# A graph-attention kernel: the small operations of two chunks' tails moved from VectorE to GpSimd, and the last adjacency tile loaded in four pieces

## The chip, the cores and the metric

The kernel runs on 1 core of one Trainium2 chip. The metric is the device time of one execution in microseconds; the time shown for a kernel is the median of its runs. One further execution was taken with the hardware profiler, and all rows below are from it.

## What is computed

The input is `x` (4096 x 128, f32), a dense 0/1 matrix `adj` (4096 x 4096, int32) and small weights. The reference, cut to what matters:

```python
h = jnp.maximum(_layernorm(x, axis=-1), 0.0)
logx = logmap0(h, c)                           # arccosh of one column, scaled by the norm of the row
Wx = logx[:, 1:] @ W_gcn
h_in = logmap0(proj(expmap0(concat(0, Wx))))
h = h_in @ W_att
e = h @ a_att[:F_] + (h @ a_att[F_:]).T
att = softmax(where(adj > 0, e, -9e15), axis=1)
h_prime = att @ h                              # 4096 x 4096 by 4096 x 128
emb = proj(elu(h_prime), c)
out = x + expmap0(sigmoid(logmap0(emb, c)), c)
```

The softmax's row term falls out of the ratio, so attention is a product of the 0/1 matrix, with each column weighted by `exp(t)`, and `h`, divided by the same product with a column of ones. Everything after that is the **tail**: per row a norm, a square root, an arccosh, a sigmoid of 127 elements, a second norm, and cosh and sinh of it.

## The kernel before, in words

**Preparation** (to about 40 us) makes `H`, the weights `w_bf` of the columns and `split`, the scaled `H` as two f16 parts, hi and lo.

**The main loop** goes over five chunks of output rows (`CHUNK = [8, 8, 8, 4, 4]` blocks of 128 rows). The 32 MB of the adjacency (64 MB as int32, cast while it is loaded) come as 64 tiles of 128 x 2048, in a ring of 20 slots. Chunks 0 to 2 have 16 tiles each, the fourth and fifth chunk, called 3 and 4, have 8 each. A tile goes through these steps:

- GpSimd issues its load (L526); from the 21st tile on it first waits until VectorE has masked the tile that held the slot.
- VectorE turns it into a weighted mask with `is_gt` and `mult` (L697): two instructions of 128 x 1024 for a tile of chunks 0 to 2, four of 128 x 512 for one of chunks 3 and 4. It raises `masked` once per tile.
- TensorE waits for `masked` and adds eight products (hi and lo) to the sums in PSUM (L963), then raises `mm_done`.

**The tail** of a chunk is cut in stages for VectorE (`tail_vector`, stages 0 to 8), phases for ScalarE (`tail_scalar`, phases 0 to 8) and a transpose on TensorE (`tail_tensor`, L511). In order: phase 0 copies the sums out of PSUM (L461); TensorE transposes; stage 0 divides (L356, L360); phase 1 is the exp of the elu (L466); stage 1 its end (L367, L370); phase 2 the squares of a row (L454; in the last chunk VectorE does half, L339); stage 2 writes the two arguments of the roots (L378, L380); phase 3 is `exp(0.5 ln)`; stage 3 refines the root with a reciprocal and makes `w` (L384 to L398); phase 4 is a log; stage 4 gives `f` (L402); phase 5 is the sigmoid, an exp per block and then a log and an exp over all (L486, L489, L491); phase 6 is again squares (L454); stage 5 gives `ns` (L411); phase 7 `exp(0.5 ln)`; stage 6 the second root (L415 to L421); phase 8 `exp`; stage 7 makes `F` and column 0 (L425 to L434) and the first half of the result rows (L348), stage 8 the second half.

**Order.** Nothing schedules the work: each engine runs its list in order. `AFTER_TILE` says behind which mask tile VectorE runs which (chunk, stage), `SCALAR_ORDER` is ScalarE's list of (chunk, phase). Below, (3, 5) is phase or stage 5 of chunk 3, and tile (4, 6) is the seventh tile of chunk 4, the 63rd of all. VectorE's list between the last tiles is `(4, 4): [(2, 7), (2, 8), (3, 2)], (4, 5): [(3, 3)], (4, 6): [(3, 4)]`, and then behind tile (4, 7) all the rest.

**The end.** SyncE waits until all tiles are masked, then stores each chunk when its `o1` (end of stage 8) is raised (L273), waits for the stores (L274), reads the flag `wide` (L277) and branches: a second, general path, which these inputs do not take, is behind it. The other engines read the same flag behind their own last work.

Of the kernel before, what the change touches and what calls it, by code (L numbers as in the profile page):

```python
# [69 lines left out]
NV, NA = len(V), len(A)  # L70
STAGES = range(9)
# [8 lines left out]
    (3, 1): [(2, 0)], (3, 2): [(2, 1)], (3, 4): [(2, 2)], (3, 5): [(2, 3)], (3, 6): [(2, 4)],  # L80
    (4, 2): [(2, 5), (3, 0)], (4, 3): [(2, 6), (3, 1)], (4, 4): [(2, 7), (2, 8), (3, 2)], (4, 5): [(3, 3)],
    (4, 6): [(3, 4)],
    (4, 7): [(3, 5), (3, 6), (4, 0), (4, 1), (4, 2), (3, 7), (3, 8)] + [(4, stage) for stage in range(3, 9)]}
# [3 lines left out]
SCALAR_ORDER += [(2, phase) for phase in range(6)] + [(3, 0), (2, 6), (2, 7), (3, 1), (2, 8)]  # L87
SCALAR_ORDER += [(3, phase) for phase in range(2, 8)] + [(4, 0), (3, 8)] + [(4, phase) for phase in range(1, 9)]


def build(nc, x, adj_t, weights, out):
# [8 lines left out]
    with ExitStack() as ctx:  # L100
# [3 lines left out]
        def sem(name):  # L104
            return ctx.enter_context(nc.semaphore(name))
# [15 lines left out]
        def prep(width):  # L121
# [108 lines left out]
        masked = sem("masked")  # L230
        mm_done = sem("mm_done")
# [6 lines left out]
        tail_act = [sem(f"tail_act{c}") for c in range(CHUNKS)]  # L238
        tail_mm = [sem(f"tail_mm{c}") for c in range(CHUNKS)]
# [20 lines left out]
        def _(eng):  # L260
# [60 lines left out]
        def tail_vector(eng, stages, n, block0, o, counts, again=False, lean=True):  # L321
# [24 lines left out]
            def result_rows(h):  # L346
# [4 lines left out]
                step(ins)  # L351
# [70 lines left out]
            if 7 in stages:  # L422
# [18 lines left out]
        def tail_scalar(eng, phases, n, o, acc_src, acc_sem, acc_val, counts, lean=True):  # L441
# [32 lines left out]
            if 3 in phases:  # L474
                eng.wait_ge(td, vb + V["one_q"])
# [582 lines left out]
```

## Time and profile before

| | |
|---|---|
| median of 3 runs | 194.81 us (194.78 to 195.14) |
| the profiled execution's own time | 194.61 us |
| its span, first to last instruction | 192.8 us |
| TensorE busy | 148.3 us (77%) |
| VectorE busy | 132.6 us (69%) |
| ScalarE busy | 86.0 us (45%) |
| GpSimd busy | 46.7 us (24%), all but 1 us of it issues of loads |
| DMA, fourth to 34th of 40 slices of the span | 210 to 216 GB/s written |

PE is TensorE, PEld its weight loads, DVE is VectorE, ACT ScalarE, POOL GpSimd, SP SyncE. L697 is line 697 of the kernel. An arrow reads out<-in; "x4" behind a row is a count of instructions. Rows of the chain of waits show the work that the end of the kernel hung on, followed back from the last instruction. Rows of the timeline give start and length in us of a merged run of equal instructions, and in brackets the idle time ahead of it with what ended it.

### The profile page before, as it was taken

The page shows a single profiled execution, that of the slowest core. Times are in us where ns is not written, and L with a number is a line of the kernel's source. Part 1 is how long each engine was busy: PE and PEld are TensorE (multiplying, and loading weights), DVE is VectorE, ACT ScalarE, POOL GpSimd, SP SyncE. Part 2 cuts the span into 40 slices and gives each one's busy share as a digit, 9 for nine tenths or more (in the row PEclk, how much of TensorE's full clock was granted, in tenths as well). Part 3 has the DMA queues.
Part 4 walks back from the last instruction along what each step waited for, and adds up shares of the span by engine and source line. Part 5 has one row for each costly group of instructions (what it writes and reads, how often), then busy time and mean ns, then how long its engine had stood idle before and what let it go on. Part 6 is the DMA issues. An engine that isn't in the chain of part 4 may idle for free.

```text
span 192.8 us, 2658 instructions
## 1 busy us (share of the span) xinstructions
PE 148.3 (77%) x768; PEld 83.4 (43%) x780; DVE 132.6 (69%) x533; ACT 86.0 (45%) x342; POOL 46.7 (24%) x72
## 2 busy tenths in 40 slices
PE   0589995249999999999999999998988786571000
PEld 0478995115565565544444544443433332130000
DVE  0899985689999410599197697468895469927550
ACT  2158996179200000555911356902354943185440
POOL 4594000026887210045226144000000000000000
PEclk9999999657999999999999999999999999996555
DMA  5999999999999999999999999999999999552101
GB/s 146 318 264 210 216 214 213 213 214 212 214 214 213 214 213 216 211 213 215 213 213 213 214 214 213 213 214 213 214 213 212 214 214 211 116 232 94 56 0 56
DMA packets 10672, 38.07 MB, mean 197 GB/s; under 512 B 1184, under 2 KB 1312, under 8 KB 10656
## 3 DMA queue, kind: packets, MB, share of 16 engines
q0 software_dynamic: 9216, 33.56, 86.8%
q1 hardware_dynamic: 1296, 4.19, 5.9%
q10 hardware_dynamic: 144, 0.13, 0.3%
q8 instruction: 6, 0.10, 0.2%
q14 instruction: 10, 0.08, 0.1%
HBM read 69.34 MB, written 2.10 MB: 371 GB/s over the span
## 4 chain that ended last, share of the span: by engine, by line
PE 43%; DMA 25%; DVE 20%; ACT 6%; issue 3%; POOL 0%; DVEq 0%
PE acc L963 31%; DMA raw<-in_adj_t_dram 23%; DVE masks L697 4%; DVE masks L562 3%; PE spare L950 3%; DMA xs<-in_x_dram 2%; DVE z L570 2%; DVE xs L348 2%; PE acc L903 2%; PE Z L912 2%; PE acc L912 2%; PE Z L511 1%; ACT y L486 1%; ACT E L454 1%; DVE y L370 1%
## 5 line engine op out<-in xcount | busy, mean ns | idle before, releaser
L963 PE MATMUL acc<-masks,split 128*128 128x512 bf16 x500 | 116.1, 383 | 9.4 <-DVE masks L697 8.8
L963 PEld LDWEIGHTS acc<-masks,split 128*128 128x128 f16 x512 | 49.9, 101 | 67.4 <-DVE masks L697 12.9
L697 DVE TENSOR_SCALAR masks<-raw,w_bf 128x1024 bf16<-128x1024 bf16 (+1 forms) x160 | 59.3, 428 | 15.6 <-DMA raw<-in_adj_t_dram 12.0
L526 POOL DMA_DIRECT2D raw<-in_adj_t_dram x64 | 45.7, 736 | 72.7 <-DVE masks L697 64.7
L454 ACT ACTIVATE E<-y 128x127 f32<-128x127 f32 x60 | 17.7, 296 | 6.8 <-DVE y L370 6.6
L862 ACT ACTIVATE hmean<-spare 128x1 f32<-128x1 f32 x1 | 0.2, 171 | 27.2 <-PE spare L950 27.2
L486 ACT ACTIVATE y<-y,s_f 128x128 f32<-128x128 f32 x32 | 9.9, 390 | 4.4 <-DVE s_f L402 4.4
L356 DVE RECIPROCAL s_rden<-Z 128x4 f32<-128x4 f32 (+1 forms) x10 | 1.7, 175 | 14.6 <-PE Z L511 14.5
L461 ACT ACTIVATE accS<-acc,hmean 128x512 f32<-128x512 f32 (+1 forms) x10 | 5.4, 595 | 13.6 <-PE acc L963 13.5
L950 PEld LDWEIGHTS spare<-c_gr,H 128*128 128x128 f32 x64 | 10.2, 200 | 2.5 <-issue 0.3
L454 ACT ACTIVATION_READ_ACCUMULATOR E<-y 128x1 f32 x60 | 11.2, 187 | 0.0
L562 DVE BATCH_NORM_STATS2 masks<-xs 128x6 f32<-128x128 f32 x32 | 6.6, 279 | 5.6 <-DMA xs<-in_x_dram 5.6
L718 DVE SCALAR_TENSOR_TENSOR split<-H,c_fg,split 128x127 f16<-128x127 f32 x32 | 9.7, 345 | 0.0
L857 ACT ACTIVATE split<-H,c_fg 128x127 f16<-128x127 f32 x32 | 9.4, 385 | 0.0
L348 DVE SCALAR_TENSOR_TENSOR xs<-y,s_F,xs 128x127 f32<-128x127 f32 x32 | 8.8, 346 | 0.0
L950 PE MATMUL spare<-c_gr,H 128*128 128x1 f32 x64 | 8.4, 235 | 0.0
L466 ACT ACTIVATE E<-y 128x512 f32<-128x512 f32 (+1 forms) x10 | 5.2, 546 | 6.4 <-DVE y L360 6.3
L511 PE MATMUL Z<-ident,accS 128*128 128x128 f32 x32 | 4.9, 283 | 3.0 <-ACT accS L461 3.0
L903 PE MATMUL acc<-masks,split 128*128 128x128 f32 x48 | 7.1, 295 | 0.1
L798 ACT ACTIVATE acc<-acc 128x127 f32<-128x127 f32 x24 | 6.5, 271 | 0.9 <-PE acc L903 0.9
L587 DVE SCALAR_TENSOR_TENSOR masks<-z 128x127 f32<-128x127 f32 x32 | 6.8, 285 | 0.0
L903 PEld LDWEIGHTS acc<-masks,split 128*128 128x128 f32 x48 | 6.6, 213 | 0.2 <-issue 0.2
(130 smaller groups left out, 134.5 us busy)
## 6 DMA issues: line engine op xcount, KB each, us to landing
raw<-in_adj_t_dram POOLq DMA_DIRECT2D x64, 512.0 KB, 33.5
xs<-in_x_dram SPq DMA_DIRECT2D x4, 512.0 KB, 7.3
out_dram<-xs SPq DMA_DIRECT2D x3, 512.0 KB, 3.8
out_dram<-xs SPq DMA_DIRECT2D x2, 256.0 KB, 2.5
masks<-in_weights_dram ACTq DMA_DIRECT2D x1, 128.5 KB, 4.9
```

The lines of the kernel that those rows point to most:

```text
L348: ins = eng.scalar_tensor_tensor(out=rows[:, b, 1:D], in0=sigo[:, b, 1:D], scalar=s["F"][:, b:b + 1], in1=rows[:, b, 1:D], op0=ALU.mult, o ...
L454: ins = eng.activation(sqo[:, b, 1:D], source[:, b, 1:D], ACT.Square, accum_out=s[sums][:, b:b + 1])
L486: ins = eng.activation(yo[:, b, :], yo[:, b, :], ACT.Exp, scale=s["f"][:, b:b + 1])
L526: eng.dma_start(raw[:, tile % SLOTS, :], adj_t[tile]).then_inc(raw_in[tile % SLOTS], 16)
L562: step(eng.bn_stats(stats[:, b, :], xs[:, b, :]))
L697: ins = eng.tensor_scalar(out=by_block(masks, tile % MASKS, c_i)[:, j, :], in0=by_block(raw, tile % SLOTS, c_i)[:, j, :], scalar1=0.0, sca ...
L718: ins = eng.scalar_tensor_tensor(out=lo[:, b, 1:D], in0=H[:, b, 1:D], scalar=c["fg"][:, b:b + 1], in1=hi[:, b, 1:D], op0=ALU.mult, op1=ALU ...
L857: ins = eng.activation(hi[:, b, 1:D], H[:, b, 1:D], ACT.Copy, scale=c["fg"][:, b:b + 1])
L903: ins = nc.tensor.matmul(zw_ring[u % 3][:, b * P:(b + 1) * P], zT[:, u * QB + b, :], wg, start=True, stop=True)
L912: ins = nc.tensor.matmul(tp_ring[u % 4][:, b * P:(b + 1) * P], zT[:, u * QB + b, :], wga, start=True, stop=True)
L950: ins = nc.tensor.matmul(spare[:, 0:1], H[:, b, :], col["gr"][:, b:b + 1], start=(b == 0), stop=(b == NB - 1))
L963: ins = nc.tensor.matmul(sums[c_i][:, I], part[:, b, :], m[:, I], start=(part is hi and b == 0), stop=(part is lo and b == NB - 1))
```

## The change

1. **Tails of chunks 2 and 3.** A new function `tail_pooled` runs on GpSimd behind its last load, first for chunk 2, then for chunk 3. It has the 24 small operations of each tail that stages 2 to 7 had on VectorE as 20 (128 x 8 or 128 x 4 elements, or twice that). ScalarE waits for `tail_pool` in their place. VectorE keeps stages 0, 1 and the result rows; its stages 7 and 8 wait for `F` of GpSimd and step `tail_dve` over the gap. Chunks 0, 1 and 4 are computed as before.
2. **Roots.** In these two tails ScalarE gives the reciprocal root, `exp(-0.5 ln)`, and GpSimd one Newton step by multiplications. `1/exp` is a second exp on ScalarE (`ren`).
3. **Order.** `AFTER_TILE` and `SCALAR_ORDER` are rewritten for chunks 2 to 4.
4. **The last tile** is loaded by four DMAs of 128 KB (1 KB in each partition) with a semaphore each, and masked piece by piece. In chunk 4 TensorE waits for `block_masked`, one step per mask instruction, in place of `masked`.
5. **The flag.** SyncE reads `wide` before it waits for the stores.

The diff, cut to its core:

```diff
 AFTER_TILE |= {
-    (3, 1): [(2, 0)], (3, 2): [(2, 1)], (3, 4): [(2, 2)], (3, 5): [(2, 3)], (3, 6): [(2, 4)],
-    (4, 2): [(2, 5), (3, 0)], (4, 3): [(2, 6), (3, 1)], (4, 4): [(2, 7), (2, 8), (3, 2)], (4, 5): [(3, 3)],
...
+    (3, 1): [(2, 0)], (3, 2): [(2, 1)], (4, 1): [(3, 0)], (4, 2): [(3, 1)], (4, 4): [(2, 7)], (4, 5): [(2, 8)],
+    (4, 7): [(4, 0), (4, 1), (4, 2), (4, 3), (4, 4), (3, 7), (3, 8), (4, 5), (4, 6), (4, 7), (4, 8)]}
...
-            eng.wait_ge(masked, TILES)
+            eng.wait_ge(block_masked, NB)
             for c in range(CHUNKS):
                 eng.wait_ge(tail_dve[c], V["o1"])
+                if c in POOLED:
+                    eng.wait_ge(tail_pool[c], G["col0"])
                 B = slice(FIRST[c], FIRST[c] + CHUNK[c])
                 eng.dma_start(out_blocks[:, B, :], xs[:, B, :]).then_inc(stored, 16)
-            eng.wait_ge(stored, 16 * CHUNKS)
-
             eng.wait_ge(wide_done, 1)
             go = eng.value_load(wide[0:1, 0:1], min_val=0, max_val=1)
+            eng.wait_ge(stored, 16 * CHUNKS)
...
-            if 7 in stages:
+            if 7 in stages and pooled is not None:
+
+                eng.wait_ge(pooled, G["F"])
+                result_rows(0, V["o0"] - V["q1"])
+            elif 7 in stages:
...
+        def tail_pooled(eng, n, block0, o, ta, tp):
...
+            eng.wait_ge(ta, A["q0"])
+            step(eng.tensor_scalar(out=spo[:, 0, :], in0=s["q"], scalar1=NORM2_MIN, scalar2=ROOT_SCALE,
+                                   op0=ALU.max, op1=ALU.mult))
+            step(eng.tensor_scalar(out=spo[:, 1, :], in0=s["q"], scalar1=1.0, scalar2=None, op0=ALU.add))
+
+            eng.wait_ge(ta, A["exp1"])
+            own("one_q")
+            step(eng.tensor_tensor(sp_ro, spo, sp_eo, op=ALU.mult))
+            own("prod")
+            step(eng.tensor_tensor(sp_no, sp_ro, sp_eo, op=ALU.mult))
+            own("near")
+            step(eng.tensor_scalar(out=sp_fo, in0=sp_no, scalar1=-0.5, scalar2=1.5, op0=ALU.mult, op1=ALU.add))
+            own("fix")
+            step(eng.tensor_tensor(sp_so, sp_ro, sp_fo, op=ALU.mult))
+            step(eng.tensor_tensor(s["ryn"], sp_eo[:, 0, :], sp_fo[:, 0, :], op=ALU.mult))
+            own("root")
+            step(eng.tensor_scalar(out=s["u"], in0=sp_so[:, 1, :], scalar1=-1.0, scalar2=EPS, op0=ALU.add, op1=ALU.max))
...
+            own("m")
+            step(eng.tensor_tensor(s["w"], s["u"], s["m"], op=ALU.add))
+            step(eng.tensor_scalar(out=s["nry"], in0=s["ryn"], scalar1=-0.5 / HALF_ROOT, scalar2=None, op0=ALU.mult))
+
+            eng.wait_ge(ta, A["ln_w"])
+            own("nry")
+            step(eng.tensor_tensor(s["f"], s["acosh"], s["nry"], op=ALU.mult))
...
+            eng.wait_ge(ta, EXP_M)
+            step(eng.tensor_tensor(s["hsum"], s["en"], s["ren"], op=ALU.add))
+            own("hsum")
+            step(eng.tensor_scalar(out=s["half"], in0=s["hsum"], scalar1=0.5, scalar2=None, op0=ALU.mult))
+            step(eng.tensor_tensor(s["diff"], s["en"], s["ren"], op=ALU.subtract))
+            own("diff")
+            step(eng.tensor_tensor(s["F"], s["diff"], s["rn_s"], op=ALU.mult))
+            step(eng.tensor_tensor(rows[:, :, 0], s["half"], rows[:, :, 0], op=ALU.add))
...
-                eng.wait_ge(td, vb + V["root2"])
-                step(eng.activation(s["en"], s["root2"], ACT.Exp, scale=HALF_ROOT))
+                columns("root2")
+                step(eng.activation(s["en"], s["root2"], ACT.Exp, scale=exp_scale))
+                if pooled is not None:
+                    step(eng.activation(s["ren"], s["root2"], ACT.Exp, scale=-exp_scale))
...
-            for tile in range(SLOTS, TILES):
+            for tile in range(SLOTS, TILES - 1):
                 eng.wait_ge(masked, tile - SLOTS + 1)
                 load(tile)
+
+
+            last = TILES - 1
+            eng.wait_ge(masked, last - SLOTS + 1)
+            for j in range(PER[-1]):
+                part = slice(j * CHUNK[-1] * P, (j + 1) * CHUNK[-1] * P)
+                eng.dma_start(raw[:, last % SLOTS, part], adj_t[last][:, part]).then_inc(piece_in[j], 16)
+            for c in POOLED:
+                tail_pooled(eng, CHUNK[c], FIRST[c], OFFSET[c], tail_act[c], tail_pool[c])
...
                 for j in range(PER[c_i]):
                     b = k * PER[c_i] + j
+                    if tile == TILES - 1:
+                        eng.wait_ge(piece_in[j], 16)
...
+                    if c_i == CHUNKS - 1:
+
+                        ins.then_inc(block_masked, 1)
...
                     for j in range(PER[c_i]):
+                        if c_i == CHUNKS - 1:
+                            eng.wait_ge(block_masked, k * PER[c_i] + j + 1)
                         for part in (hi, lo):
                             ins = part_products(c_i, k, part, j)
                     ins.then_inc(mm_done, 1)
```

What the order does to the engines, at three places. First VectorE between the masks (L697 before, L807 now) of tile (4, 4) and those of tile (4, 6). Before:

```order
L697 TENSOR_SCALAR masks<-raw,w_bf 128x512 [waits mm_done,raw_in0]
L425 RECIPROCAL s_ren<-s_en 128x8 [waits tail_act2]
L427 TENSOR_TENSOR s_hsum<-s_en,s_ren 128x8 [waits tail_dve2]
L428 TENSOR_TENSOR s_diff<-s_en,s_ren 128x8
L430 SCALAR_TENSOR_TENSOR s_F<-s_diff,s_rn 128x8 [waits tail_dve2]
L434 SCALAR_TENSOR_TENSOR xs<-s_hsum,xs 128x8
L348 SCALAR_TENSOR_TENSOR xs<-y,s_F,xs 128x127 [waits tail_dve2]
L348 SCALAR_TENSOR_TENSOR xs<-y,s_F,xs 128x127 x7
L378 TENSOR_SCALAR sp<-s_q 128x4 [waits tail_dve3,tail_act3]
L380 TENSOR_SCALAR sp<-s_q 128x4
L697 TENSOR_SCALAR masks<-raw,w_bf 128x512 [waits mm_done,raw_in1]
L384 RECIPROCAL sp_r<-sp_e 128x2x4 [waits tail_act3]
```

Now:

```order
L807 TENSOR_SCALAR masks<-raw,w_bf 128x512 [waits mm_done,raw_in0]
L365 SCALAR_TENSOR_TENSOR xs<-y,s_F,xs 128x127 [waits tail_pool2]
L365 SCALAR_TENSOR_TENSOR xs<-y,s_F,xs 128x127 x3
L807 TENSOR_SCALAR masks<-raw,w_bf 128x512 [waits mm_done,raw_in1]
L365 SCALAR_TENSOR_TENSOR xs<-y,s_F,xs 128x127 x4
L807 TENSOR_SCALAR masks<-raw,w_bf 128x512 [waits mm_done,raw_in2]
```

The small operations are gone from between the masks, and the eight result rows of chunk 2 stand in two groups, the first of which waits for GpSimd. Second, ScalarE from the log for `w` of chunk 3 on (L481 before, L577 now). Before:

```order
L481 ACTIVATE s_acosh<-s_w 128x4 [waits tail_dve3]
L486 ACTIVATE y<-y,s_f 128x128 [waits tail_dve3]
L489 ACTIVATE y<-y 128x512 [waits tail_act3]
L491 ACTIVATE y<-y 128x512 [waits tail_act3]
L454 ACTIVATE E,s_ssq<-y 128x127 [waits tail_act3]
L497 ACTIVATE s_ln<-s_ns 128x4 [waits tail_dve3]
L499 ACTIVATE s_e<-s_ln 128x4 [waits tail_act3]
L461 ACTIVATE accS<-acc,hmean 128x256 [waits mm_done]
```

Now:

```order
L577 ACTIVATE s_acosh<-s_w 128x4 [waits tail_pool3]
L582 ACTIVATE y<-y,s_f 128x128 [waits tail_pool3]
L585 ACTIVATE y<-y 128x512 [waits tail_act3]
L587 ACTIVATE y<-y 128x512 [waits tail_act3]
L557 ACTIVATE accS<-acc,hmean 128x256 [waits mm_done]
L550 ACTIVATE E,s_ssq<-y 128x127 [waits tail_act3]
L562 ACTIVATE E<-y 128x256 [waits tail_dve4] x2
L593 ACTIVATE s_ln<-s_ns 128x4 [waits tail_pool3]
```

The copy of chunk 4's sums stands ahead of chunk 3's second squares, still behind its sigmoid. Third, GpSimd, whose list ended with the loads, from the end of chunk 2's tail to `w` of chunk 3:

```order
L519 TENSOR_TENSOR s_hsum<-s_en,s_ren 128x8 [waits tail_act2]
L524 TENSOR_TENSOR s_F<-s_diff,s_rn_s 128x8 [waits tail_pool2]
L525 TENSOR_TENSOR xs<-s_half,xs 128x8
L476 TENSOR_SCALAR sp<-s_q 128x4 [waits tail_act3]
L482 TENSOR_TENSOR sp_r<-sp,sp_e 128x2x4 [waits tail_pool3,tail_act3]
L484 TENSOR_TENSOR sp_near<-sp_r,sp_e 128x2x4 [waits tail_pool3]
L486 TENSOR_SCALAR sp_fix<-sp_near 128x2x4 [waits tail_pool3]
L488 TENSOR_TENSOR sp_s<-sp_r,sp_fix 128x2x4 [waits tail_pool3]
L495 TENSOR_TENSOR s_w<-s_u,s_m 128x4 [waits tail_pool3]
```

Chunk 3's arithmetic cannot begin before chunk 2's is complete, and nearly every instruction waits for the one before it.

## Rows read from the trace of the kernel before

**Rows 1.** The page's head and two lines of its 40 slices: clock, bytes.

```profile
span 192.8 us, 2658 instructions
...
PEclk9999999657999999999999999999999999996555
...
GB/s 146 318 264 210 216 214 213 213 214 212 214 214 213 214 213 216 211 213 215 213 213 213 214 214 213 213 214 213 214 213 212 214 214 211 116 232 94 56 0 56
```

**Rows 2.** View of L526 alone, the issues of tiles (4, 5) and (4, 7).

```profile
L526 POOL DMA_DIRECT2D raw<-in_adj_t_dram x1: 692/692/692, 117.8 to 117.8; - x1
DMA to landing us min/median/max: 45.5/45.5/45.5
...
L526 POOL DMA_DIRECT2D raw<-in_adj_t_dram x1: 530/530/530, 119.7 to 119.7; - x1
DMA to landing us min/median/max: 48.5/48.5/48.5
```

**Rows 3.** Timeline, last four mask tiles, rows of chunk 2, last products.

```profile
161.51 1.14 DVE L697 TENSOR_SCALAR masks<-raw,w_bf 128x512 bf16<-128x512 bf16 x4
163.27 2.18 DVE L348 SCALAR_TENSOR_TENSOR xs<-y,s_F,xs 128x127 f32<-128x127 f32 x8
165.51 1.14 DVE L697 TENSOR_SCALAR masks<-raw,w_bf 128x512 bf16<-128x512 bf16 x4
168.73 1.13 DVE L697 TENSOR_SCALAR masks<-raw,w_bf 128x512 bf16<-128x512 bf16 x4
169.67 2.75 PE L963 MATMUL acc<-masks,split 128*128 128x512 bf16 x12
```

**Rows 4.** The chain of waits, ScalarE from chunk 3's `f` to chunk 4's sums.

```profile
168.74 0.08 DVE s_f L402
168.85 1.29 ACT y L486 x4
170.16 0.64 ACT y L489
...
171.48 1.28 ACT E L454 x8
```

**Rows 5.** Timeline, chunk 4's sums copied, then its first root on VectorE.

```profile
173.41 0.82 ACT L461 ACTIVATE accS<-acc,hmean 128x256 f32<-128x256 f32 x2
178.08 0.21 ACT L476 ACTIVATE sp_e<-sp 128x8 f32<-128x8 f32 x1 [0.86 <-DVE sp L380]
178.32 0.21 ACT L478 ACTIVATE sp_e<-sp_e 128x8 f32<-128x8 f32 x1
178.23 0.18 DVE L425 RECIPROCAL s_ren<-s_en 128x4 f32<-128x4 f32 x1 [0.18 <-issue]
179.96 0.20 DVE L384 RECIPROCAL sp_r<-sp_e 128x8 f32<-128x8 f32 x1
```

**Rows 6.** Timeline of GpSimd at its start: all its arithmetic.

```profile
0.76 0.20 POOL L517 MEMSET ident<- 128x128 f32 x1 [0.29 <-POOLq L1048]
1.20 0.28 POOL L519 TENSOR_SCALAR_AFFINE_SELECT ident<-ident 128x128 f32<-128x128 f32 x1 [0.24 <-POOL ident L517]
1.44 0.20 POOL L521 MEMSET masks<- 1x128 f32 x1
1.58 0.20 POOL L522 MEMSET masks<- 1x128 f32 x1
```

**Rows 7.** A run of masks on VectorE, and L526's issue under it.

```profile
101.50 3.25 DVE L697 TENSOR_SCALAR masks<-raw,w_bf 128x1024 bf16<-128x1024 bf16 x8
...
L526 POOL DMA_DIRECT2D raw<-in_adj_t_dram x1: 2200/2200/2200, 102.7 to 102.7; - x1
```

**Rows 8.** Timeline, then view of L277: last store, then the flag's read.

```profile
188.29 0.34 SPq L273 DMA_DIRECT2D out_dram<-xs  x1
...
L277 SPq TENSOR_LOAD <-wide x1: 466/466/466, 191.2 to 191.2; - x1
L277 SPq FUSED_REGOPS  x1: 181/181/181, 191.7 to 191.7; - x1
```

More of the change, by code:

```diff
@@ L70 @@
 NV, NA = len(V), len(A)
+POOLED = (2, 3)
+EXP_M = A["exp_n"] + 1
+G = {n: i + 1 for i, n in enumerate(
+    ["lift", "one_q", "prod", "near", "fix", "root", "ryn", "u", "m", "w", "nry", "f", "ns", "prod2", "near2", "fix2",
+     "root2", "rn", "rn_s", "hsum", "half", "diff", "F", "col0"])}
 STAGES = range(9)
@@ L79 @@
 AFTER_TILE |= {
[L80 to L83 removed]
+    (3, 1): [(2, 0)], (3, 2): [(2, 1)], (4, 1): [(3, 0)], (4, 2): [(3, 1)], (4, 4): [(2, 7)], (4, 5): [(2, 8)],
+    (4, 7): [(4, 0), (4, 1), (4, 2), (4, 3), (4, 4), (3, 7), (3, 8), (4, 5), (4, 6), (4, 7), (4, 8)]}
 SCALAR_ORDER = [(c, phase) for c in range(2) for phase in PHASES]
[L87 to L88 removed]
+SCALAR_ORDER += [(2, phase) for phase in range(6)] + [(3, 0), (2, 6), (3, 1), (2, 7), (3, 2), (2, 8)]
+SCALAR_ORDER += [(3, 3), (3, 4), (3, 5), (4, 0), (3, 6), (4, 1), (3, 7), (4, 2), (3, 8)]
+SCALAR_ORDER += [(4, phase) for phase in range(3, 9)]
 def build(nc, x, adj_t, weights, out):
@@ L230, in build @@
         masked = sem("masked")
+        block_masked = sem("block_masked")
+        piece_in = [sem(f"piece_in{j}") for j in range(PER[-1])]
         mm_done = sem("mm_done")
@@ L238, in build @@
         tail_act = [sem(f"tail_act{c}") for c in range(CHUNKS)]
+        tail_pool = [sem(f"tail_pool{c}") if c in POOLED else None for c in range(CHUNKS)]
         tail_mm = [sem(f"tail_mm{c}") for c in range(CHUNKS)]
@@ L344, in tail_vector, with result_rows @@
             rows = xs[:, bass.ds(block0, n), :]
-            def result_rows(h):
+            def result_rows(h, steps=1):
                 for b in halves_of[h]:
@@ L350, in result_rows @@
                                                    op0=ALU.mult, op1=ALU.add)
-                step(ins)
+                step(ins, steps)
             if 0 in stages:
@@ L442, in tail_scalar @@
+        def tail_scalar(eng, phases, n, o, acc_src, acc_sem, acc_val, counts, lean=True, pooled=None):
             td, ta, tm, vb, ab, mb = counts
@@ L447, in tail_scalar, with columns @@
             halves_of = [range(h * n // 2, (h + 1) * n // 2) for h in range(2)]
+            root_scale = 0.5 if pooled is None else -0.5
+            exp_scale = HALF_ROOT if pooled is None else 2.0 * HALF_ROOT
             def step(ins, steps=1):
                 ins.then_inc(ta, steps)
+            def columns(name):
+                if pooled is None:
+                    eng.wait_ge(td, vb + V[name])
+                else:
+                    eng.wait_ge(pooled, G[name])
             def square_sums(source, sums, blocks):
@@ L691, in mask_tile @@
                 tile = TILE0[c_i] + k
-                eng.wait_ge(raw_in[tile % SLOTS], 16 * (tile // SLOTS + 1))
+                if tile < TILES - 1:
+                    eng.wait_ge(raw_in[tile % SLOTS], 16 * (tile // SLOTS + 1))
                 if tile >= MASKS:
```

55 lines of the change are left out of this document (42 added, 13 removed).

## The prediction

> **What bounds the kernel now.** I began with the page. Its DMA line stays at 210 to 216 GB/s from the fourth slice to the 34th, about 14 to 164 us of a span of 192.8 [rows 1]: until then the stream of adjacency tiles sets the time, and nothing in this change touches its rate. Then I asked when the stream ends. The load of tile (4, 5) is issued at 117.8 and lands 45.5 us later, at 163.3; that of the last tile, (4, 7), is issued at 119.7 and lands at 168.2 [rows 2]; tiles are 2.45 us apart, so (4, 4) landed near 160.8 and (4, 6) at 165.7. So 24.6 us of the span lie behind the last byte, and the change can only work there.
>
> Third, the timeline of that stretch. VectorE masks (4, 4) at 161.51, 0.7 us after landing, and (4, 5) at 165.51, which is 2.2 us after landing: between them stand the small operations and eight result rows of chunk 2, 2.18 us [rows 3]. It has nearly caught up at (4, 7), 168.73, but TensorE has not: its last twelve products run from 169.67 to 172.42 [rows 3].
>
> Fourth, the chain of waits. Where chunk 4's tail begins, the chain does not come from TensorE but from ScalarE, which has been in one unbroken run since it got `f` of chunk 3: exps from 168.85, a log, an exp, then squares from 171.48 [rows 4], two small roots, and at 173.41 at last the copy of chunk 4's sums [rows 5]. That is 1.0 us after the last product. From there a serial tail follows: ScalarE gives chunk 4's first root at 178.32 + 0.21 = 178.53, but VectorE takes it only at 179.96, since chunk 3's last stage and result rows, from 178.23, stand in front [rows 5]. The last store is issued at 188.29, the flag is read from 191.2 [rows 8].
>
> **The price of an operation on GpSimd.** This decides everything, and the trace has no such operation. What it has: two memsets that wait for nothing start 0.14 us apart (1.44 and 1.58), a memset of the whole identity takes 0.20, and the select that waits for it starts 0.24 after its end, 0.44 from start to start [rows 6]. For an operation that depends on the one before it I so have bounds of 0.14, as if the wait were free, and 0.44. I take 0.30: the memset's 0.20, which is for 128 elements where these have 4 to 16, but with inputs to read, and half of the hand-over of 0.24, because the select's includes settings that come only with it. A free one costs 0.14.
>
> Beside this GpSimd can be shut out. Eight masks run on VectorE from 101.50 to 104.75, and the load issue that began at 102.7 took 2.20 us in place of the 0.53 that others take [rows 7, 2]: it ended at 104.87, 0.12 us behind the whole run. A run of masks thus blocks GpSimd to its end. Whether a run of result rows blocks it too, the trace does not tell.
>
> **Term A, when chunk 4's sums are copied (173.41 now).** There are two limits, and the later one counts.
>
> TensorE. Tile (4, 6) lands at 165.7, its first mask is out 0.3 later, and sixteen products of 0.23 (2.75 / 12, [rows 3]) end at 166.0 + 3.7 = 169.7. The last piece lands by 168.2; with its mask and two products it needs 0.8, so it is in at 169.0 and has 0.7 us of slack. The smaller packets of the four pieces may cost between nothing and half a microsecond, both inside that slack; I take nothing. The three further load issues (0.53 each) come when GpSimd has nothing else to do, more than 20 us ahead of its first arithmetic. So the copy can begin at 169.8, which is 3.6 us early.
>
> ScalarE. The copy stands behind phase 5 of chunk 3, which takes 171.48 - 168.85 = 2.63 us from `f` [rows 4]. To meet 169.8, `f` must be there by 167.2. GpSimd starts on the end of chunk 2's tail near 160.0: chunk 3's second elu stage is now behind tile (4, 2) instead of (4, 3), so ScalarE's squares end near 159.4 and its two exps for chunk 2 near 159.9. From there to `f` GpSimd has 16 operations in a row, 10 that wait for the one before or for ScalarE and 6 free ones: 3.0 + 0.8, plus 0.8 for ScalarE's log, exp and log (0.21 each, [rows 5]) and hand-overs. That is 4.6 us, `f` at 164.6, and with 0.44 it is 166.0: in time, if GpSimd were left alone. It is not. From 160.8 on VectorE masks four tiles at 1.14 us; three runs lie in the way, 3.4 us, which takes `f` to 168.0, into the fourth run, so 168.4, and the copy to 171.0. If the two groups of result rows (2 x 1.1 us, [rows 3]) block as well, VectorE is one nearly unbroken run from 162.3 to 168.0, `f` is at 170.3 and the copy at 172.9. The ends of this term are 3.6 and, with 0.44 an operation and all blocked, -1.6. Between 2.4 and 0.5 I take **1.7**: rows with their start-to-start of 0.26 us leave GpSimd some openings, as I read it, but the piece of trace that would tell is missing.
>
> What waits for this on VectorE's side: stage (2, 7) now waits for `F` of GpSimd, and the masks of (4, 5) to (4, 7) are queued behind it. `F` comes near 162.3, the masks of (4, 4) are out at 162.0, and (4, 5) lands at 163.3. So 0.3 us of waiting costs nothing; each microsecond of `F` beyond 162.6 would push all masks that are left.
>
> **Term B, between the copy and chunk 4's first root on VectorE.** The 1.8 us of chunk 3's last stage leave the gap between 178.53 and 179.96: 1.38 us come back, as the rows move under phase 5 of chunk 4, where VectorE idles for 2.6 us. In exchange ScalarE now has more between the copy and that root: 1.2 us of squares, and phase (3, 8) of 0.45 us, which waits for four dependent operations of GpSimd. At 0.30 each they end 4.4 us behind the copy, and (4, 3) begins at 5.1 instead of 178.08 - 173.41 = 4.67 [rows 5]; at 0.44 at 5.6. I take 0.6 lost, so B is **0.8**, with ends of 0.3 and 1.3.
>
> **Term C, the flag.** The read takes 0.47 and 0.18 us and a little between, 191.2 to about 192.0, all of it behind the landing of the last store [rows 8]. It moves under the 2.9 us of that store: **0.8**, ends 0.6 and 0.8.
>
> **At no price.** Stages 2 to 6 of chunk 2 leave VectorE in the chunk-3 stretch, where DMA is the limit: hidden there before, worth nothing gone. The second exp (0.21) for each chunk is counted in B. The one semaphore wait per mask instruction on TensorE in chunk 4 falls into stretches where it waits for masks anyhow. If the DMA stream were faster than it is, VectorE's relief would count before 160 us as well; here it does not.
>
> **The sum.** A 1.7 + B 0.8 + C 0.8 = 3.3 us. The profiled execution took 194.61, 1.8 more than its span, so 191.3; the median is 0.2 above it, so **191.5**.
>
> **Rivals.**
> 1. *GpSimd stays hidden.* Masks do not shut out small operations as they do a load issue, or an operation is near 0.14. For it: the arithmetic touches 4 to 16 elements. Against it: rows 7. Then A is 3.6, B 1.3, C 0.8: 194.8 - 5.7 = 189.1.
> 2. *Result rows block as masks do.* A 0.5, B 0.8, C 0.8: 192.7. The Trainium skill, page "SBUF — State Buffer", section "Who interferes with whom", states this: a VectorE instruction with two inputs in SBUF, which a result row is, contends with a GpSimd instruction that reads SBUF, for the whole instruction. By that rule this rival is the right one, and my forecast 1.2 us too low; no row here shows it, since load issues read no tile.
> 3. *Slower.* An operation costs 0.44 or more from start to start and everything on VectorE blocks it. Then chunk 3's arithmetic waits for the last mask at 168.2 and needs 7 x 0.44 + 0.3 + 0.8 = 4.2 us to `f`, 172.4; the copy is at 175.0 (A -1.6), B is 0.5, C 0.8: -0.3, slower by 0.3, 195.1. The point from which it decides is 0.42 an operation; each further 0.1 costs 1.1 us, by 7 operations ahead of `f` and 4 ahead of (3, 8). At 0.6 it is 196.9.
> 4. *The relief does nothing*, because `F` is late, VectorE stands in its queue and all masks slip: with `F` near 164 the last masks are out at 170, A is near 1, and only B and C stay. Near 193.
>
> **How the numbers follow.** Forecast (some blocking, 0.30) 0.38; rival 1 0.20; rival 2 with rival 4 0.28; rival 3 0.14. The range takes in rival 1 and the near part of rival 3: 189.0 to 195.6. What a measurement of this kernel can tell from no change is about 0.2%, 0.4 us. Faster by more than that: 0.83, everything but rival 3 and a little of rival 2; within it 0.05; slower 0.12.
>
> **What would show it.** In the new timeline the copy of chunk 4's sums should begin between 171 and 172.5, directly behind ScalarE's phase 5 of chunk 3, not behind TensorE; the last products should end near 169.8; operations of GpSimd should stand still while masks run and follow each other by 0.3 us otherwise; VectorE should take chunk 4's first root at once; less than 1.0 us should lie between the last landing and the end of the span. A copy directly behind the last product means rival 1; GpSimd silent during result rows rival 2; steps of 0.4 and more in free stretches rival 3. The prediction is wrong if the landing of the last tile moves by more than a microsecond from 168.2.

## The result and the profile after

| | before | changed |
|---|---|---|
| median, us | 194.88 (194.78 to 195.14, 4 runs) | 188.81 (188.62 to 189.12, 4 runs) |
| ratio to before | | 0.969 [0.967, 0.971] |
| profiled execution, us | 194.61 | 188.9 |
| its span, us | 192.8 | 187.1 |

The change takes 6.1 us off; 3.3 were forecast. The result lies 0.2 us below the range of 189.0 to 195.6, and within 0.3 us of what rival 1 gave, 189.1. Terms A to C in the new trace, against [rows 5, 8] (last column: the forecast with its ends):

| term | before | after | measured | predicted |
|---|---|---|---|---|
| A, copy of chunk 4's sums begins | 173.41 | 169.84 | 3.57 | 1.7 (-1.6 to 3.6) |
| B, from it to chunk 4's first root on VectorE | 6.55 | 5.19 | 1.36 | 0.8 (0.3 to 1.3) |
| C, from the last store's issue to the end of the span | 4.5 | 3.7 | 0.8 | 0.8 (0.6 to 0.8) |

Their sum is 5.7 us, which is the difference of the two spans. A lies at its far end and B just beyond its own, and the two together make up the whole miss in the trace: A gave 1.9 us more than forecast, B 0.6.

The page of the changed kernel, its head, busy times and two lines of slices:

```profile
span 187.1 us, 2684 instructions
PE 149.8 (80%) x780; PEld 84.1 (45%) x780; DVE 127.8 (68%) x493; ACT 85.9 (46%) x344; POOL 60.3 (32%) x123
PEclk9999999955999999999999999999999999999555
GB/s 136 331 260 212 215 215 215 210 215 212 215 212 213 215 214 216 208 215 213 213 215 214 214 214 215 211 215 213 214 212 216 211 212 216 210 129 300 36 56 58
```

The stream is the same as in [rows 1], 208 to 216 GB/s up to the 35th slice. What lies behind its end has become shorter.

The timeline of the changed kernel from the end of chunk 2's arithmetic to chunk 4's copy, GpSimd (POOL), VectorE (DVE), TensorE and ScalarE (ACT); columns are start, length, engine, line, operation, tiles:

```profile
160.25 0.20 POOL L524 TENSOR_TENSOR s_F<-s_diff,s_rn_s 128x8 f32<-128x8 f32 x1
...
160.86 1.14 DVE L807 TENSOR_SCALAR masks<-raw,w_bf 128x512 bf16<-128x512 bf16 x4 [1.33 <-DMA raw<-in_adj_t_dram]
...
161.92 1.16 DVE L365 SCALAR_TENSOR_TENSOR xs<-y,s_F,xs 128x127 f32<-128x127 f32 x4
162.15 0.20 POOL L484 TENSOR_TENSOR sp_near<-sp_r,sp_e 128x8 f32<-128x8 f32 x1
162.44 0.20 POOL L486 TENSOR_SCALAR sp_fix<-sp_near 128x8 f32<-128x8 f32 x1
162.72 0.20 POOL L488 TENSOR_TENSOR sp_s<-sp_r,sp_fix 128x8 f32<-128x8 f32 x1
...
163.30 1.15 DVE L807 TENSOR_SCALAR masks<-raw,w_bf 128x512 bf16<-128x512 bf16 x4 [0.23 <-DMA raw<-in_adj_t_dram]
163.42 0.33 POOL L492 TENSOR_SCALAR s_m<-sp_s 128x4 f32<-128x4 f32 x1
163.83 0.20 POOL L495 TENSOR_TENSOR s_w<-s_u,s_m 128x4 f32<-128x4 f32 x1
164.12 0.37 POOL L496 TENSOR_SCALAR s_nry<-s_ryn 128x4 f32<-128x4 f32 x1
164.64 0.20 POOL L500 TENSOR_TENSOR s_f<-s_acosh,s_nry 128x4 f32<-128x4 f32 x1
164.87 1.28 ACT L582 ACTIVATE y<-y,s_f 128x128 f32<-128x128 f32 x4 [0.60 <-POOL s_f L500]
...
166.18 3.63 PE L1078 MATMUL acc<-masks,split 128*128 128x512 bf16 x16 [0.56 <-DVE masks L807]
...
169.84 0.84 ACT L557 ACTIVATE accS<-acc,hmean 128x256 f32<-128x256 f32 x2 [2.35 <-PE acc L1078]
```

Three operations of GpSimd (L484, L486, L488) run under the result rows at 0.20 us each, 0.28 to 0.29 from start to start; those under the masks of (4, 5) last 0.20, 0.33 and 0.37. None waits for the end of a run. So `f` of chunk 3 is complete at 164.84 instead of 168.8, ScalarE finishes phase 5 with 2.35 us to spare, and the copy stands directly behind TensorE's last product (166.18 + 3.63). VectorE masks (4, 5) at 163.30, with its landing, where it was 2.2 us late.

The chain of waits behind the copy:

```profile
169.84 0.84 ACT accS L557 x2
170.68 1.16 ACT E L550 x8
171.84 0.65 ACT E L562 x2
...
172.90 0.31 POOL s_prod L507
173.28 0.39 POOL s_near L509
173.75 0.25 POOL s_fix L511
...
174.78 0.22 ACT sp_e L574
175.03 0.21 DVE sp_r L401
```

GpSimd is on it, between ScalarE's exps and phase (3, 8), which gives `s_en` of chunk 3: here its operations do count, and stand 0.32 to 0.47 us apart. VectorE takes the root as soon as it is there.

### The profile page after: what moved, and what is told of

Read it like the earlier page. It is cut to its first block, busy times and chain, and to the rows that moved or that the text cites. A ratio compares the mean times of both kernels' runs of the same rounds, so it can differ in the third digit from the quotient of the medians.

```text
span 187.1 us, 2684 instructions
## 1 busy us (share of the span) xinstructions
PE 149.8 (80%) x780; PEld 84.1 (45%) x780; DVE 127.8 (68%) x493; ACT 85.9 (46%) x344; POOL 60.3 (32%) x123
## 4 chain that ended last, share of the span: by engine, by line
PE 49%; DMA 27%; ACT 9%; DVE 9%; issue 2%; POOL 1%; DVEq 0%
PE acc L1078 39%; DMA raw<-in_adj_t_dram 25%; PE spare L1065 3%; DMA xs<-in_x_dram 3%; ACT acc L913 2%; PE Z L1027 2%; PE acc L1027 2%; DVE masks L669 2%; PE acc L1018 2%; DVE z L677 1%; PE Z L1010 1%; ACT split L922 1%; ACT E L550 1%; DVE masks L807 1%; PE Z L609 1%
## 5 line engine op out<-in xcount | busy, mean ns | idle before, releaser
L807 DVE TENSOR_SCALAR masks<-raw,w_bf 128x1024 bf16<-128x1024 bf16 (+1 forms) x160 | 59.5, 431 | 16.2 <-DMA raw<-in_adj_t_dram 12.2
L476 POOL TENSOR_SCALAR sp<-s_q 128x8 f32<-128x8 f32 (+1 forms) x2 | 0.7, 346 | 20.4 <-ACT E L550 20.3
```

What stands on the lines that cost most here:

```text
L807: ins = eng.tensor_scalar(out=by_block(masks, tile % MASKS, c_i)[:, j, :], in0=by_block(raw, tile % SLOTS, c_i)[:, j, :], scalar1=0.0, sca ...
```

## The experiments

Each edit is made in the changed kernel (188.81) unless it says otherwise; times are medians, ratios are to the kernel before.

### The flag, the pieces, TensorE's waits

`flag_late` puts SyncE's read of the flag behind the stores again:

```diff
+            eng.wait_ge(stored, 16 * CHUNKS)
             eng.wait_ge(wide_done, 1)
             go = eng.value_load(wide[0:1, 0:1], min_val=0, max_val=1)
-            eng.wait_ge(stored, 16 * CHUNKS)
```

> The changed kernel with one thing undone: SyncE reads the flag behind its wait for the stores, as before. Theory (the end is serial: last store, landing, read, branch): 0.8 us slower than the changed kernel's 188.8, so 189.6. Rival (the read cost nothing before, since the other engines were as late): 188.8.

189.61 (189.29 to 189.85), ratio 0.972 [0.970, 0.974]: 0.8 us more, as forecast for term C.

`one_load` brings the last tile in one load; `tile_wait` keeps the pieces, but TensorE waits in chunk 4 for all four masks of a tile; `one_load_tile_wait` does both:

```diff
-            for j in range(PER[-1]):
...
-                eng.dma_start(raw[:, last % SLOTS, part], adj_t[last][:, part]).then_inc(piece_in[j], 16)
+            load(last)
```

```diff
-                            eng.wait_ge(block_masked, k * PER[c_i] + j + 1)
+                            eng.wait_ge(block_masked, (k + 1) * PER[c_i])
```

> The last tile in one load again, TensorE still waiting mask by mask. Theory (TensorE is the limit at the copy of chunk 4's sums, with 16 products from 166.2 to 169.8): the whole tile lands at 168.2, its masks follow each other by 0.28 and the products by 0.46, so the last ends near 170.4, 0.6 later: 189.4. Rival (the pieces' smaller packets cost what they give): 188.8. Rival (GpSimd or ScalarE is the limit there): 188.8.

> The pieces kept, but TensorE waits in chunk 4 for all four masks of a tile. Theory (TensorE is the limit): the products of tile (4, 6) start near 167.0 in place of 166.2 and those of (4, 7) follow at once, end near 170.6, 0.8 later: 189.6. Rival (it is not): 188.8.

> Both: the last tile in one load and TensorE waiting for whole tiles, so nothing of that part of the change is left. Theory: the last tile's masks end at 169.35, its eight products at 171.3, 1.5 later: 190.3. If the two halves simply add, 190.2.

189.67, 189.60 and 190.56 (ratios 0.973 [0.971, 0.975], 0.973 [0.971, 0.975], 0.977 [0.975, 0.979]): 0.9, 0.8 and 1.75 us more; the first and the third came 0.3 above what was expected. The timeline of the third, last two tiles and the copy:

```profile
167.14 1.90 PE L1073 MATMUL acc<-masks,split 128*128 128x512 bf16 x8 [0.55 <-DVE masks L802]
169.60 1.90 PE L1073 MATMUL acc<-masks,split 128*128 128x512 bf16 x8 [0.56 <-DVE masks L802]
171.54 0.84 ACT L557 ACTIVATE accS<-acc,hmean 128x256 f32<-128x256 f32 x2 [3.88 <-PE acc L1073]
```

TensorE now idles between the tiles (169.04 to 169.60) and the copy is 1.70 later. Each edit moves the time because TensorE bounds the copy.

### Which part brings term A

`small_on_dve` takes both tables of order and the small operations back to before, and keeps pieces, mask-by-mask waits and the early flag. `new_order_on_dve` keeps ScalarE's new order, with all small operations on VectorE:

```diff
-POOLED = (2, 3)
+POOLED = ()
...
+    (4, 1): [(3, 0)], (4, 2): [(2, 5), (3, 1)], (4, 3): [(2, 6), (3, 2)], (4, 4): [(2, 7), (3, 3)],
+    (4, 5): [(3, 4), (2, 8)],
+    (4, 7): [(4, 0), (3, 5), (4, 1), (3, 6), (4, 2), (4, 3), (4, 4), (3, 7), (3, 8)] + [(4, s) for s in range(5, 9)]}
```

> The kernel before with the pieces, the waits by mask and the early flag, but all small operations on VectorE in their old places and both orders as before. Theory (ScalarE's run behind chunk 3's f is the limit there, so pieces alone give nothing): only the flag's 0.8 us comes, 194.1. Rival (the pieces pay for themselves wherever they stand): 0.7 to 1.5 less, near 193.

> The changed kernel with all small operations on VectorE and roots with reciprocals; ScalarE's list is the changed one, VectorE's stages stand as early as its waits allow. It tells how much of the gain is the order and how much is GpSimd. Theory (GpSimd matters because VectorE's small operations and result rows hold back masks and f of chunk 3): the last product ends near 171.0, 1.2 later than with GpSimd, and chunk 4's first root is 0.5 later still: 190.5. Rival (the order does it all): 188.8. Rival (GpSimd does it all): near 194.

The first: 193.88, ratio 0.995 [0.993, 0.997], 0.9 us below the kernel before as it ran beside it (194.77), of which the flag is 0.8. Its timeline:

```profile
165.98 7.04 PE L1075 MATMUL acc<-masks,split 128*128 128x512 bf16 x24 [2.10 <-DVE masks L804]
168.73 0.15 DVE L416 SCALAR_TENSOR_TENSOR s_f<-s_acosh,s_ryn 128x4 f32<-128x4 f32 x1
173.48 0.82 ACT L554 ACTIVATE accS<-acc,hmean 128x256 f32<-128x256 f32 x2
```

The copy is where it was in [rows 5]: pieces and finer waits bring 0.1 us, less than the runs differ among themselves, while VectorE's masks are late and ScalarE is behind `f`. The same two edits are worth 1.75 us in the changed kernel.

The second: 191.51 (190.4 to 191.96, 6 runs), ratio 0.983 [0.981, 0.985]. Timeline of its profiled run, of 190.4:

```profile
165.72 0.15 DVE L421 SCALAR_TENSOR_TENSOR s_f<-s_acosh,s_ryn 128x4 f32<-128x4 f32 x1
170.90 0.84 ACT L559 ACTIVATE accS<-acc,hmean 128x256 f32<-128x256 f32 x2 [2.39 <-PE acc L1080]
176.56 0.20 DVE L403 RECIPROCAL sp_r<-sp_e 128x8 f32<-128x8 f32 x1 [0.52 <-ACT sp_e L576]
```

This run meets the expectation (190.5), but the median lies 1.0 above; four of six runs took 191.4 to 192.0, and no profile shows one of those, so what makes them longer is open. Beside pieces and finer waits, which both kernels have, the order is worth 2.4 us by the medians (193.88 to 191.51), up to 3.5 by the fastest run, and GpSimd the other 2.7, or 1.6. No run has the small operations on GpSimd in the old order. In the profiled run the loss is plain: VectorE, with the small operations between its masks, lets TensorE end 1.06 later, and chunk 4's first root comes 0.47 later behind the copy.

### How much room the copy has

`late8` and `late16` put 8 or 16 idle products, each waiting for the one before, ahead of chunk 3's first product on GpSimd:

```diff
+            if o == 8:
+                for i in range(8):
+                    eng.tensor_tensor(idle[:, :, :], spo[:, :, :], sp_eo[:, :, :], op=ALU.mult).then_inc(idle_done, 1)
+                    eng.wait_ge(idle_done, i + 1)
```

> Eight idle operations, each waiting for the one before, ahead of chunk 3's first product on GpSimd: 8 x 0.29 = 2.3 us. Theory (f at 164.8 has 2.3 us of slack before ScalarE's phase 5 would push the copy at 169.8): 188.8, at most 0.3 more. Rival (GpSimd's chain is on the path): 2.3 more, 191.1.

> Sixteen of them, 4.6 us. Theory (slack of 2.3): f near 169.5, copy near 172.1, 2.3 more, 191.1. Rival (no slack): 4.6 more, 193.4.

188.94, ratio 0.969 [0.967, 0.971], and 191.03, 0.980 [0.977, 0.982]. Timeline of `late16`:

```profile
161.91 4.40 POOL L486 TENSOR_TENSOR idle<-sp,sp_e 128x8 f32<-128x8 f32 x16 [0.56 <-ACT sp_e L580]
...
168.98 0.20 POOL L506 TENSOR_TENSOR s_f<-s_acosh,s_nry 128x4 f32<-128x4 f32 x1
171.72 0.82 ACT L563 ACTIVATE accS<-acc,hmean 128x256 f32<-128x256 f32 x2
```

Sixteen products under masks and result rows take 4.40 us, 0.28 each. Only when `f` comes 4.3 us later, beyond the 2.35 of slack, does the copy move, by 1.9 (and the time by 2.2). Once more the chain is not shut out by what VectorE runs in this stretch.

### What shuts GpSimd out

Still, the load issue of [rows 7] was held for 2.20 us, and the changed kernel shows one of 2.2 us as well. The trace of the kernel before has 13 more held issues that the prediction did not use, from 44.6 to 60.4, each of 1.14 us. The first of them, and the masks beside it:

```profile
44.58 1.14 POOL L526 DMA_DIRECT2D raw<-in_adj_t_dram  x1 [1.36 <-DVE masks L697]
44.72 0.88 DVE L697 TENSOR_SCALAR masks<-raw,w_bf 128x1024 bf16<-128x1024 bf16 x2
```

It ends at 45.72, 0.12 behind the second mask, while VectorE goes on without a pause, with two-input instructions of 128x127. For a load issue "held to the end of the masks" is thus right, with 1024 elements; the question is whether it carries over to arithmetic. Five kernels put idle operations on GpSimd; the first, `probe`, eight in a row between load issues at several places, as products of 128x8 or of 128x128:

```diff
+                if tile in PROBES:
+                    width = PROBES[tile]
+                    for i in range(8):
+                        eng.tensor_tensor(probe_out[:, 0:width], probe_in[:, 0:width], probe_in[:, 0:width],
+                                          op=ALU.mult).then_inc(probe_done, 1)
+                        probes[0] += 1
+                        eng.wait_ge(probe_done, probes[0])
```

> The changed kernel with idle products on GpSimd between loads: eight dependent ones of 128 x 8 elements ahead of the loads of the 23rd, 41st and 53rd tile, eight of 128 x 128 ahead of the 31st and 57th. VectorE is then in masks, or in masks and two-input operations, without a pause. It leaves out nothing. My prediction's step (a run of masks shuts GpSimd out to its end): an operation that begins in a run ends 0.1 us behind the run, durations of 0.5 to 2 us; eight of them need several runs. Theory now (a small operation waits at most for the mask in progress): start to start 0.29 outside masks and 0.3 to 0.5 inside, none over 0.6. Rival (it is the width that counts, since a load issue makes many writes): 128 x 8 slips through and 128 x 128 is held to the end of the run.

One run, 189.26. View of its line:

```profile
L644 POOL TENSOR_TENSOR probe_out<-probe_in x40: 198/384/7220, 44.6 to 115.1; 128x8 f32<-128x8 f32 x24, 128x128 f32<-128x128 f32 x16
```

The five places differ. Where the first product came in at 55.3, with 128x128 elements, it took 7.22 us; at 103.2, with 128x8, 2.35, to the end of a run of eight masks. Where it came in at 44.6 (128x8), 82.2 (128x8) and 110.7 (128x128), VectorE was in an unbroken run with masks of 1024 too, and the first product took 0.23, 0.37 and 0.57. Two of the places in the timeline, then their first products in the view of the line:

```profile
81.25 1.67 DVE L821 TENSOR_SCALAR masks<-raw,w_bf 128x1024 bf16<-128x1024 bf16 x4
82.21 4.15 POOL L644 TENSOR_TENSOR probe_out<-probe_in 128x8 f32<-128x8 f32 x8 [10.19 <-DVE masks L821]
...
102.26 3.26 DVE L821 TENSOR_SCALAR masks<-raw,w_bf 128x1024 bf16<-128x1024 bf16 x8
103.23 4.29 POOL L644 TENSOR_TENSOR probe_out<-probe_in 128x8 f32<-128x8 f32 x8 [2.86 <-DVE masks L821]
...
L644 POOL TENSOR_TENSOR probe_out<-probe_in x1: 369/369/369, 82.2 to 82.2; 128x8 f32<-128x8 f32 x1
...
L644 POOL TENSOR_TENSOR probe_out<-probe_in x1: 2348/2348/2348, 103.2 to 103.2; 128x8 f32<-128x8 f32 x1
```

Both came 0.17 us behind the start of the third mask of their run. So neither "masks block" nor "masks do not block" holds, not even for one width of mask and one size of product; that no product takes over 0.6 us, as expected, is refuted as well. `probe_narrow` and `probe_wide` run 56 products of 128x8, or 24 of 128x128, in one row behind the last load:

> The changed kernel with 56 idle dependent products of 128 x 8 elements on GpSimd behind its last load, where it idled for 20 us. They lie beside pairs of masks, small operations, a run of eight result rows and a run of four masks. It leaves out nothing. Theory (an operation is held only to the end of the mask in progress, and result rows do not hold it): all start 0.28 apart during result rows and when VectorE is idle, and none takes over 0.6. Rival (it is held to the end of a run, as one of the first probe was for 2.3 us): some take as long as what is left of the run, up to 1.1.

> The same with 24 products of 128 x 128 elements. Theory (width decides: an operation that reads longer than the pause between two of VectorE's is held to the end of a run): 0.46 alone, over 1 us in the run of eight result rows and the masks behind them. Rival (width does not matter): 0.46 to 0.8 everywhere.

One run each, 189.36 and 188.60; no product took over 0.39 us in the first or 0.52 in the second, so width alone does not hold one up either. In `probe_narrow` eight result rows and eight masks of 512 lie in the way:

```profile
130.11 2.32 DVE L368 SCALAR_TENSOR_TENSOR xs<-y,s_F,xs 128x127 f32<-128x127 f32 x8
132.35 2.31 DVE L816 TENSOR_SCALAR masks<-raw,w_bf 128x512 bf16<-128x512 bf16 x8
```

```profile
L648 POOL TENSOR_TENSOR probe_out<-probe_in x18: 200/200/201, 129.9 to 134.6; 128x8 f32<-128x8 f32 x18
```

All 18 products of that stretch last 0.20 us. It is VectorE that pays: rows and masks take 2.32 and 2.31 in place of 2.18 and 2.18. In `probe_wide` it pays more; its rows, then its masks, which begin after the last product:

```profile
130.45 3.71 DVE L368 SCALAR_TENSOR_TENSOR xs<-y,s_F,xs 128x127 f32<-128x127 f32 x8
134.07 2.18 DVE L816 TENSOR_SCALAR masks<-raw,w_bf 128x512 bf16<-128x512 bf16 x8
```

The two engines take turns, instruction by instruction, and a GpSimd operation of 0.40 us makes each result row wait. `probe_entry` then asked whether the width of the mask, the size of the operation or the moment of entry makes the long hold: 20 products of 128x8 where 128x128 had taken 7.2 us, and 24 begun before the run of eight masks of 1024.

```diff
-PROBES = {22: 8, 30: 128, 40: 8, 52: 8, 56: 128}
+PROBES = {30: (8, 20), 51: (8, 24)}
```

> Idle products of 128x8 on GpSimd, each waiting for the one before, at two places: 20 of them from about 55.5 us, where VectorE runs pairs of 1024-element masks and of two-input instructions without a pause (there one product of 128x128 had taken 7.2 us), and 24 of them from about 100 us, begun before the eight result rows and the run of eight 1024-element masks, 102.3 to 105.5 (there one product of 128x8 that came in the middle of the run had taken 2.35). Theory W (a run of wide masks shuts GpSimd out until it ends): at the second place one product stands from about 102.3 to 105.5, 3.2 us; at the first place single ones take several us. Theory E (what counts is whether GpSimd comes in while VectorE's instructions already overlap; a chain that is under way keeps its turn, as it did with 512-element masks): no product takes over 0.5 us, and VectorE's masks follow each other at the products' pace. Theory S (at the first place, the size of the operation decides, not the place): products of 128x8 there take 0.2 to 0.4, whatever happens at the second. Time of the whole kernel: 188.5 to 190.

```profile
L644 POOL TENSOR_TENSOR probe_out<-probe_in x4: 198/231/7020, 55.2 to 62.8; 128x8 f32<-128x8 f32 x4
...
L644 POOL TENSOR_TENSOR probe_out<-probe_in x8: 198/318/319, 102.3 to 104.9; 128x8 f32<-128x8 f32 x8
```

One run, 188.88. These are views of the products' line in two stretches. The small product is held 7.0 us too, from 55.19 until VectorE first pauses, at 62.1: S is out. The chain begun before the run of wide masks keeps its turn through it, 0.32 us each: W is out there. That a chain under way keeps its turn, as E has it, holds here; that no product takes over 0.5 us does not, by the 7.0. `probe_late` sends latecomers, with one input behind masks of 1024, with two behind masks of 512:

```diff
-                        eng.tensor_tensor(probe_out[:, 0:width], probe_in[:, 0:width], probe_in[:, 0:width],
+                        eng.tensor_scalar(out=probe_out[:, 0:width], in0=probe_in[:, 0:width], scalar1=2.0,
...
+            for late in LATE:
+                eng.wait_ge(masked, late)
+                for i in range(3):
+                    eng.tensor_tensor(probe_out[:, 0:8], probe_in[:, 0:8], probe_in[:, 0:8],
```

> Idle operations of 128x8 on GpSimd that come in late, while VectorE is already in a run: six with one input (TENSOR_SCALAR) at each of the two places where a product with two inputs was held, from about 55.2 us (7.0 us) and from about 103.2 us (2.35 us); and three products with two inputs behind each of two mask tiles of chunk 3, which come into runs of 512-element masks, near 133.4 and 142.2 us. Theory W2 (a late comer is held only behind 1024-element masks, one input or two): the first operation lasts 7 us at 55.2 and about 2.3 at 103.2; the products near 133.4 and 142.2 last under 0.5. Theory I (a late comer is held if it has two inputs): the operations at 55.2 and 103.2 last 0.2 to 0.5; the products near 133.4 and 142.2 are held to the end of their runs, 1 to 2 us. Theory L (every late comer is held to the end of its run) has against it the operation of 0.45 us at 142.68 of the changed kernel; by it all four places show one long operation. Time of the whole kernel: 188.5 to 190.

```profile
L645 POOL TENSOR_SCALAR probe_out<-probe_in x1: 7018/7018/7018, 55.0 to 55.0; 128x8 f32<-128x8 f32 x1
...
L645 POOL TENSOR_SCALAR probe_out<-probe_in x1: 2339/2339/2339, 102.6 to 102.6; 128x8 f32<-128x8 f32 x1
...
L660 POOL TENSOR_TENSOR probe_out<-probe_in x6: 200/202/434, 133.2 to 142.5; 128x8 f32<-128x8 f32 x6
```

One run, 188.78. One input or two, the latecomer is held at these two places with masks of 1024; behind masks of 512 none is held over 0.43 us, though only the one at 141.76 came into a run, as VectorE was idle at 133.2; the changed kernel has one more that came into such a run, at 142.68, of 0.45 us. I and L fall. W2 passes here, but not as a rule: by `probe`, three latecomers with masks of 1024 got in. What is shown is less. Every hold of arithmetic over 2 us stood beside masks of 1024 (five of the eight entries into an unbroken run with such masks), and none was found beside masks of 512, of which chunks 3 and 4 consist, while the load issue of [rows 7], on which the forecast rested, stood in a run of 1024. At 55 us two-input instructions of 128x127 stand between pairs of wide masks; load issues got in there, the product did not. What decides whether arithmetic is held at its entry stays open, and so does whether masks of 512 never hold it.

### A shorter end

From the chain behind the copy I tried two more edits on chunk 4's tail: `shorter_end_nosplit` divides the first half before the second reciprocals, and has ScalarE compute the reciprocal of its last exp as a second exp with the sign turned, which saves an operation of VectorE; `shorter_end` also issues the last store as two halves.

```diff
-            for c in range(CHUNKS):
+            for c in range(CHUNKS - 1):
...
+            for h in range(2):
+                eng.wait_ge(tail_dve[CHUNKS - 1], V[f"o{h}"])
+                B = slice(NB - 4 + 2 * h, NB - 2 + 2 * h)
+                eng.dma_start(out_blocks[:, B, :], xs[:, B, :]).then_inc(stored, 16)
```

> The changed kernel with two edits of chunk 4's tail: VectorE divides the first half before it takes the reciprocals of the second (z0 0.25 earlier), and ScalarE gives 1/exp as a second exp, with the difference ahead of the sum on VectorE (F 0.18 earlier). Theory (from the copy at 169.8 on, every operation on the chain counts in full): 0.4 faster than the changed kernel, 188.4. Rival (GpSimd's four operations for chunk 3 ahead of phase (3, 8) are on the chain, so the 0.25 of the division is lost): 188.6.

> The same, and the last store in two halves, the first issued behind the first two result rows. Theory (a landing of 128 KB is shorter than one of 256 KB): 0.3 faster again, 188.1. Rival (the landing is a fixed time): as without, 188.4.

188.62 (188.47 to 188.68), ratio 0.968 [0.966, 0.969], and 188.32 (188.17 to 188.48), 0.966 [0.965, 0.968]. Each lies 0.2 above its expectation: the edits gain 0.2 and 0.3 us, the first no more than the medians of the kernel before differ (194.77 to 194.96). The rival of `shorter_end_nosplit` was right, and gave its time, 188.6: from the copy to chunk 4's first root it takes 5.17 us (169.65 to 174.82) against 5.19, so the earlier division brings nothing, as GpSimd's operations ahead of phase (3, 8) are on the path. The split store brought the 0.3 that was expected. The last is the fastest kernel here, 0.5 below the changed one.

## Why the prediction was right or wrong

**What bounds the kernel: right.** Nothing moved before the end of the stream; the last piece landed near 168.3 (issue 121.8, 46.5 us), 168.2 was said. TensorE was to end at 169.7, with the copy at 169.8: 169.81 and 169.84. That the piece loads cost nothing held as well.

**The price of an operation: right.** 0.30 us from start to start was taken for one that depends, between 0.14 and 0.44; in chunk 2, VectorE idle, they stand 0.30 apart, in chunk 3 under result rows 0.28 to 0.29, and up to 0.47 behind the copy, a little beyond the bound. Half of the hand-over of 0.24 was given to the select alone, for which no row spoke; between these operations it is 0.08 to 0.10. Without blocking `f` was to come at 164.6; it was complete at 164.84.

**The step that failed: "A run of masks thus blocks GpSimd to its end".** It carried a load issue's 2.20 us [rows 7] over to small operations in another stretch. From it came `f` at 168.4, the copy at 171.0 and A of 1.7. In its place the trace shows no operation held: in this stretch masks lengthened operations by at most 0.17 us (0.37 against 0.20) and result rows by at most 0.05, `f` was complete at 164.84, the copy began at 169.84 behind TensorE, and A was 3.57. For load issues beside 1024-element masks the step stands, by the issues of 1.14 and 2.20 us, so "0.53 that others take" is true only of some; for arithmetic it fails even beside such masks, by the chain of `probe_entry` and three entries of `probe`. That rows 7 were masks of 1024 and rows 3 masks of 512 stood in both groups, and I did not weigh it. Why some operations are held is not known. The bound of 3.6, in the text as an end, is what happened.

**F of chunk 2.** 162.3 was said, 160.45 came: 0.5 of it because GpSimd could begin at 159.48 instead of 160.0, the rest by the same step; rival 4 had no ground left.

**Term B: right in kind, too small.** 0.6 us was taken off for squares and for phase (3, 8), where the prediction's own 5.1 against 4.67 would make it 0.43. GpSimd's four operations ended 4.43 us behind the copy, as forecast (4.4); what was mis-sized is the step from there to chunk 4's first root on ScalarE, 0.27 us where 0.7 were counted, as the two exps of phase (3, 8) take 0.24 together and not 0.45. That root began 4.70 us behind the copy (174.54), 4.67 before: the squares fill time in which ScalarE had waited for VectorE. So nearly all of 1.38 came back.

**Term C: exact**, 0.8 in the trace and by `flag_late`.

**The rivals.** Rival 1 had the right mechanism (small operations are not held as a load issue is) and the right time, and got 0.20. Rival 2 stood on result rows. They lengthened operations by at most 0.05 us in place, and none in `probe_narrow`; the other way round they waited. The Trainium skill, page "SBUF — State Buffer", section "Who interferes with whom", has the pair of ports held for a whole instruction by whichever engine comes first. The turns of `probe_wide`, 3.71 us for eight rows in place of 2.18, agree with that. So do two operations of chunk 2's tail in the changed kernel (L513, L516), which lasted 0.38 and 0.48 us in place of 0.20 to 0.23 beside VectorE's longer two-input instructions (L387, 128x256, 0.43 us) and ended within 0.1 us behind them. That eight rows in a row keep GpSimd out was the rival's step from one instruction to a run; it fails, since one row's turn is 0.26 us and GpSimd gets the next. The 7.0 us behind some 20 instructions agree with neither reading. Rival 3 needed both errors and had none of them. With more weight on the near end of A the range would have begun below 188.8.

## What to carry to other kernels

A hold seen on one kind of instruction is evidence for that kind, size and moment; before a sum rests on it, list in what the place of the change differs (here a load issue against arithmetic, and 1024 against 512 elements) and give the other end of the bound more than a fifth. Small dependent chains did well on GpSimd here, at 0.3 us a step and up to 0.47, where VectorE was short of time and had short instructions; long GpSimd operations were paid for by VectorE. Finer loads and waits were worth 0.1 us before the engine behind them was relieved and 1.75 after: find which engine ends last before splitting.

## What was not expected of the hardware

With a GpSimd chain under way, VectorE and GpSimd took turns at an instruction's end: 56 products of 128x8 stretched eight result rows from 2.18 to 2.32 us, products of 128x128 to 3.71. A GpSimd chain under way kept its turn through masks of 1024 (0.32 us each). One that entered during an unbroken VectorE run with such masks, even with a single input of 8 elements, waited 2.34 us in one place and 7.02 in another, until VectorE paused; in three others its first operation took 0.23 to 0.57 us. Load issues beside such masks ended 0.12 us behind the last of a pair or run, after 1.14 or 2.20 us in place of 0.53. Into runs of 512-element masks arithmetic got in within 0.45 us.
